# The last feed-forward tile in column halves, and inverse roots of the layer norms as a power on GpSimd

**Profiler page.** The page is one execution under the profiler, slowest core; times in us unless marked ns, Lnnn a source line. Parts: engine busy times, 40 slices in busy tenths (PEclk is TensorE's granted clock), DMA queues, the critical chain, the costliest instruction groups (busy, mean ns, idle before and its releaser), DMA issues.

```text
span 1283.6 us, 20121 instructions; the slowest of 8 cores (1280.4 to 1283.6 us)
## 1 busy us (share of the span) xinstructions
PE 1242.5 (97%) x6050; PEld 588.5 (46%) x6050; DVE 923.5 (72%) x2214; ACT 417.5 (33%) x579; POOL 171.5 (13%) x94
## 2 busy tenths in 40 slices
PE   3998999999999999999999999999998999999996
PEld 1443554554554644444444444444443444444442
DVE  4772697686886877876876786687668777877745
ACT  1321332332423423322422332231143344433442
POOL 2000200201001001001001001101212211322222
PEclk9999999999999999999999999999998999999998
DMA  9998503303313143033114303235962454433231
GB/s 174 195 173 141 183 16 83 132 9 83 116 34 123 42 99 115 9 100 121 44 36 113 107 9 99 91 76 88 208 166 103 132 129 133 133 130 117 83 132 65
DMA packets 95162, 132.93 MB, mean 104 GB/s; under 512 B 67520, under 2 KB 67520, under 8 KB 92240
## 3 DMA queue, kind: packets, MB, share of 16 engines
q1 hardware_dynamic: 91600, 107.54, 28.1%
q0 software_dynamic: 3168, 23.07, 10.8%
q10 hardware_dynamic: 288, 1.05, 0.3%
HBM read 96.48 MB, written 42.21 MB: 108 GB/s over the span
## 4 chain that ended last, share of the span: by engine, by line
PE 95%; DVE 3%; DMA 1%; issue 1%; another core or an unknown queue 0%; ACT 0%; POOL 0%; DVEq 0%; SPq 0%; ACTq 0%; POOLq 0%
PE ps_s L403 35%; PE ps_o L434 35%; PE ps_k L478 9%; PE ps_v L508 8%; PE ps_r L493 8%; PE ps_e L434 1%; DMA yb<-xin 1%; DVE xrT L808 1%; DVE zb L818 0%; DVE sto L665 0%; DVE sto L664 0%; PE ps_o L382 0%; POOL x1b L371 0%; DVE xkT L808 0%
## 5 line engine op out<-in xcount | busy, mean ns | idle before, releaser
L434 PE MATMUL ps_o<-V_sb,gT 128*128 128x512 bf16 x2048 | 446.8, 379 | 4.3 <-DMA V_sb<-vv 3.3
L403 PE MATMUL ps_s<-ln1T,K_sb 128*128 128x512 bf16 (+2 forms) x2304 | 446.2, 356 | 1.1 <-DVE ln1T L702 1.1
L403 PEld LDWEIGHTS ps_s<-ln1T,K_sb 128*128 128x128 bf16 x2304 | 225.7, 98 | 220.4 <-issue 4.0
L434 PEld LDWEIGHTS ps_o<-V_sb,gT 128*128 128x128 bf16 x2048 | 199.6, 98 | 244.1 <-issue 5.5
L567 ACT ACTIVATE gT<-ps_s 128x512 bf16<-128x512 f32 (+2 forms) x288 | 158.0, 550 | 264.1 <-PE ps_s L403 263.9
L755 DVE TENSOR_TENSOR tmp<-gT 128x512 f32<-128x512 bf16 (+2 forms) x279 | 185.0, 665 | 54.0 <-ACT gT L567 33.8
L356 POOL TENSOR_TENSOR yb<-yb,xr 128x1024 f32<-128x1024 f32 x33 | 79.2, 2399 | 800.9 <-ACT yb L543 800.9
L763 DVE TENSOR_TENSOR acc<-acc,tmp 128x512 f32<-128x512 f32 (+2 forms) x279 | 179.3, 643 | 1.3 <-DVE acc L763 0.5
L478 PE MATMUL ps_k<-xkT,Wk_sb 128*128 128x512 bf16 x512 | 114.8, 386 | 3.4 <-ACT rl L605 3.4
L493 PE MATMUL ps_r<-Wr_sb,xrT 128*128 128x512 bf16 x512 | 115.7, 379 | 0.0
L508 PE MATMUL ps_v<-Wv_sb,kaT 128*128 128x512 bf16 x512 | 115.7, 379 | 0.0
(11 more groups left out here) (94 smaller groups left out, 645.7 us busy)
## 6 DMA issues: line engine op xcount, KB each, us to landing
x1s<-yb SPq DMA_DIRECT2D x32, 512.0 KB, 2.9
x1b<-x1s SPq DMA_DIRECT2D x32, 512.0 KB, 3.2
out<-x1b SPq DMA_DIRECT2D x32, 512.0 KB, 2.6
xr<-xin SPq DMA_DIRECT2D x31, 512.0 KB, 4.6
xa<-xin SPq DMA_DIRECT2D x27, 512.0 KB, 5.7
ln2d<-ln2b SPq DMA_DIRECT2D x33, 256.0 KB, 2.3
K_sb<-kT POOLq DMA_DIRECT2D x8, 1024.0 KB, 35.8
V_sb<-vv POOLq DMA_DIRECT2D x8, 1024.0 KB, 83.2
```

Of the source, the lines that this page charges most:

```text
L403: i = pe.matmul(ps_s[use % 3][:, 0:COLS[c]], K_sb[:, o + d * 512:o + d * 512 + 128], ln1T[:, d * 512:d * 512 + COLS[c]], start=(d == 0), s ...
L434: i = pe.matmul(bank[:, h * 512:(h + 1) * 512], gT[:, s * 512 + o:s * 512 + o + 128], V_sb[:, s * D + h * 512:s * D + (h + 1) * 512], star ...
```

**Timings so far.**

| | before |
|---|---|
| median of 3 runs (lowest to highest) | 1286.09 us (1284.23 to 1286.64) |
| the profiled execution | 1284.64 us |
| its span on the slowest core, core 5 | 1283.6 us |
| TensorE matmul busy | 1242.5 us (97%) |
| VectorE busy | 923.5 us (72%) |
| ScalarE busy | 417.5 us (33%) |
| GpSimd busy | 171.5 us (13%) |
| chain that ended last | PE 95%, DVE 3%, DMA 1%, issue 1% |

**Reference program.**

```python
# layer norm without weights: (x - mean) / sqrt(var + 1e-5)
x = x + LN(attn(LN(x)))
x = x + LN(ffn(LN(x)))
def attn(x):        # keys, values: 4096 x 1024
    g = gelu(x @ keys.T)
    w = g / norm(g, axis=-1) * sqrt(4096)
    return w @ values
def ffn(x):         # x_prev: the row before
    xr = mu_r * x + (1 - mu_r) * x_prev
    xk = mu_k * x + (1 - mu_k) * x_prev
    return sigmoid(xr @ W_r.T) * (square(relu(xk @ W_k.T)) @ W_v.T)
```

**Patch.** Scale and bias of the layer norms behind the first chunk (of the attention's input, its output, the feed-forward's input and its output) are no longer worked out by seven or eight VectorE steps. VectorE stops at the variance plus epsilon; GpSimd raises it to the power -0.5 and makes the bias (`root`), in the order of the loop below. The last tile, u = 31, is worked by halves of its 1,024 columns: TensorE finishes `ps_v` one half after the other, VectorE gates and takes statistics half by half, then ScalarE scales the first half while VectorE scales the second and adds its residual in one instruction; VectorE then adds the residual of the first half, and ScalarE the bias of the second. SyncE's queue stores the first half, ScalarE's the second. GpSimd has no part in the last tile beyond the root.

```diff
+                    cols = slice(0, D if u < 31 else 512)
+                    sp.dma_start(out=out[u * 128:(u + 1) * 128, cols], in_=x1b[u % 4][:, cols]
...
+            def root(st, done, mask=None):
+                nonlocal roots
+                r, b = st[:, 20:21], st[:, 21:22]
+                pool.tensor_tensor(out=r, in0=st[:, 14:15], in1=half, op=ALU.pow
+                                   ).then_inc(s_root, 1)
+                roots += 1
+                pool.wait_ge(s_root, roots)
+                if mask is not None:
+                    pool.tensor_tensor(out=r, in0=r, in1=mask, op=ALU.mult).then_inc(s_root, 1)
+                    roots += 1
+                    pool.wait_ge(s_root, roots)
+                pool.tensor_scalar(out=b, in0=st[:, 12:13], scalar1=r, scalar2=-1.0,
+                                   op0=ALU.mult, op1=ALU.mult).then_inc(done, 1)
+
+            def ln1_root(c, i):
+                n = BASE[c] + i
+                pool.wait_ge(s_v1, n + 1 - 4)
+                root(st1[n % 2], s_ln1)
...
+            def out_root(u):
+                pool.wait_ge(s_vy, u + 1)
+                root(sto[u % 2], s_yst)
...
+            pool.wait_ge(s_half, 1)
+            for c in range(NCH):
+                if c > 0:
+                    attn_root(c - 1, NT[c - 1] - 1)
+                    if c == 1:
+                        ln2_root(0, 2)
+                    residual(BASE[c] - 1)
+                    ln2_root(c - 1, NT[c - 1] - 1)
+                if c == NCH - 1:
+                    load_weights()
+                if c == 0:
+                    for i in range(NT[1]):
+                        ln1_root(1, i)
+                    attn_root(0, 0)
+                    residual(0)
+                    attn_root(0, 1)
+                    residual(1)
+                    ln2_root(0, 0)
+                    attn_root(0, 2)
+                    residual(2)
+                    ln2_root(0, 1)
+                    continue
+                for w in range(NT[c]):
+                    if w >= 1:
+                        attn_root(c, w - 1)
+                    for i in ln1_during(c, w):
+                        ln1_root(c + 1, i)
+                    if w >= 1:
+                        residual(BASE[c] + w - 1)
+                        ln2_root(c, w - 1)
...
+            attn_root(NCH - 1, NT[-1] - 1)
+            residual(NTALL - 1)
+            ln2_root(NCH - 1, NT[-1] - 1)
             for u in range(32):
+                out_root(u)
+                if u == 31:
+                    continue
                 pool.wait_ge(s_x1b[u % 4], 16 * (u // 4 + 1))
                 pool.wait_ge(s_z, u + 1)
                 pool.tensor_tensor(out=x1b[u % 4], in0=x1b[u % 4], in1=zb[u % 2], op=ALU.add
...
+                    if u == 31:
+
+                        for h in range(2):
+                            for di in range(8):
+                                i = pe.matmul(ps_v[1][:, h * 512:(h + 1) * 512],
+                                              kaT[:, di, t * 128:(t + 1) * 128],
+                                              Wv_sb[:, di * D + h * 512:di * D + (h + 1) * 512],
+                                              start=(di == 0), stop=(di == 7))
+                            i.then_inc(p_v, 1)
+                        continue
...
-            ffn_rows(31)
+
+            st = sto[1]
+            act.wait_ge(s_yst, 32)
+            act.activation(out=zb[1][:, 0:512], in_=zb[1][:, 0:512], func=AF.Identity,
+                           bias=st[:, 21:22], scale=st[:, 20:21]).then_inc(s_z, 1)
+            act.wait_ge(s_last1, 1)
+            act.activation(out=x1b[3][:, 512:1024], in_=x1b[3][:, 512:1024], func=AF.Identity,
+                           bias=st[:, 21:22]).then_inc(s_last2, 1)
+            act.wait_ge(s_last2, 1)
+            act.dma_start(out=out[31 * 128:, 512:1024], in_=x1b[3][:, 512:1024]
+                          ).then_inc(s_end, 16)
+            act.wait_ge(s_end, 16)
...
-            def scale_bias(st, sem_done, mask=None):
...
-                dve.scalar_tensor_tensor(out=b, in0=st[:, 12:13], scalar=-1.0, in1=r,
-                                         op0=ALU.mult, op1=ALU.mult).then_inc(sem_done, 1)
...
                 moments(st, attn_bank(n))
-                stepped(dve.tensor_scalar(out=st[:, 14:15], in0=st[:, 13:14], scalar1=256.0,
-                                          scalar2=l2e[:, t:t + 1], op0=ALU.mult, op1=ALU.add))
-                scale_bias(st, s_post)
+                dve.tensor_scalar(out=st[:, 14:15], in0=st[:, 13:14], scalar1=l2e[:, t:t + 1],
+                                  scalar2=None, op0=ALU.add).then_inc(s_vp, 1)
...
-            gate(31)
+
+            st = sto[1]
+            dve.wait_ge(s_tanh, 32)
+            dve.wait_ge(s_out, 30)
+            for h in range(2):
+                cols = slice(h * 512, (h + 1) * 512)
+                dve.wait_ge(p_v, 32 + h)
+                stepped(dve.scalar_tensor_tensor(out=zb[1][:, cols], in0=tb[1][:, cols],
+                                                 scalar=1.0, in1=ps_v[1][:, cols],
+                                                 op0=ALU.add, op1=ALU.mult))
+                stepped(dve.bn_stats(st[:, 6 * h:6 * h + 6], zb[1][:, cols]))
+            stepped(dve.bn_aggr(st[:, 12:14], st[:, 0:12]))
+            dve.tensor_scalar(out=st[:, 14:15], in0=st[:, 13:14], scalar1=4 * EPS,
+                              scalar2=None, op0=ALU.add).then_inc(s_vy, 1)
+            dve.wait_ge(s_x1b[3], 16 * 8)
+            dve.wait_ge(s_yst, 32)
+            dve.scalar_tensor_tensor(out=x1b[3][:, 512:1024], in0=zb[1][:, 512:1024],
+                                     scalar=st[:, 20:21], in1=x1b[3][:, 512:1024],
+                                     op0=ALU.mult, op1=ALU.add).then_inc(s_last1, 1)
+            dve.wait_ge(s_z, 32)
+            dve.tensor_tensor(out=x1b[3][:, 0:512], in0=x1b[3][:, 0:512], in1=zb[1][:, 0:512],
+                              op=ALU.add).then_inc(s_out, 1)
```

More of the change, by code:

```diff
@@ L102, in build_program @@
         s_step = sem("dve_step")
+        s_v1, s_vp, s_v2, s_vy = (sem("ln1_var"), sem("attn_var"), sem("ln2_var"),
+                                  sem("out_var"))
+        s_half, s_root = sem("minus_half"), sem("pool_step")
         s_ln1, s_post, s_ln2 = sem("ln1_scale"), sem("attn_scale"), sem("ln2_scale")
@@ L106, in build_program @@
         s_y, s_yst = sem("gated"), sem("out_scale")
+        s_last1, s_last2, s_end = sem("last_scaled"), sem("last_rows"), sem("st_last")
         s_n1, s_gel, s_evt, s_yat, s_n2 = (sem("ln1_rows"), sem("gelu"), sem("transposed_out"),
@@ L123, in build_program @@
         sto = [sb(ctx, f"sto_{i}", [128, 24], F32) for i in range(2)]
+        half = sb(ctx, "half", [128, 1], F32)
         l2e = sb(ctx, "l2e", [128, 4], F32)
@@ L330, in sp_program @@
                     sp.wait_ge(s_out, u + 1)
-                    sp.dma_start(out=out[u * 128:(u + 1) * 128, :], in_=x1b[u % 4]
+                    cols = slice(0, D if u < 31 else 512)
+                    sp.dma_start(out=out[u * 128:(u + 1) * 128, cols], in_=x1b[u % 4][:, cols]
                                  ).then_inc(s_ost[u % 4], 16)
@@ L342, in pool_program @@
             pool.memset(ones, 1.0).then_inc(s_ones, 1)
+            pool.memset(half, -0.5).then_inc(s_half, 1)
             pool.wait_ge(s_xr[0], 16)
@@ L357, in residual @@
                                    ).then_inc(s_x1, 1)
[L359 to L367, removed]
+            roots = 0
@@ new lines, in ln1_root, with attn_root, ln2_root @@
+            def ln1_root(c, i):
+                n = BASE[c] + i
+                pool.wait_ge(s_v1, n + 1 - 4)
+                root(st1[n % 2], s_ln1)
+            def attn_root(c, t):
+                n = BASE[c] + t
+                pool.wait_ge(s_vp, n + 1)
+                root(stp[n % 2], s_post)
+            def ln2_root(c, t):
+                n = BASE[c] + t
+                pool.wait_ge(s_v2, n + 1)
+                if t >= TILES[c]:
+                    pool.wait_ge(s_msk, 16)
+                root(st2[n % 2], s_ln2, msk_sb[:, 0:1] if t >= TILES[c] else None)
@@ new lines, in out_root, with load_weights @@
+            def out_root(u):
+                pool.wait_ge(s_vy, u + 1)
+                root(sto[u % 2], s_yst)
+            def load_weights():
+                pool.wait_ge(p_s, NSB * NCH)
+                for name, dram, dst in (("k", wkT, Wk_sb), ("r", wrT, Wr_sb), ("v", wvT, Wv_sb)):
+                    for h in range(2):
+                        pool.dma_start(out=dst[:, h * 4096:(h + 1) * 4096],
+                                       in_=dram[h * 128:(h + 1) * 128, :]).then_inc(s_w[name][h], 16)
@@ L716, in ln1_stats @@
                 moments(st, ln1_x(c, i))
-                stepped(dve.tensor_scalar(out=st[:, 14:15], in0=st[:, 13:14], scalar1=EPS,
-                                          scalar2=256.0, op0=ALU.add, op1=ALU.mult))
-                scale_bias(st, s_ln1)
```

(9 more changed lines are left out.)

**Estimate beforehand.** TensorE, busy for 97% of the span, was taken to bound the kernel. Savings of 4.2 to 4.7 us behind the last matmul and about 0.5 us from a TensorE wait led to 1281.3 us, range 1278.8 to 1284.6.

**After the run.** Run time went down by 0.75%.

The changed kernel took 1276.23 us (median of 4 runs, 1275.57 to 1276.68) against 1286.32 us before (4 runs): ratio 0.9925, 95% interval 0.9907 to 0.9942, about 10 us faster.

The account below looks back on a forecast made before the run.

Parts of the forecast that it names:

- the tail: Serial work on one tile behind the last matmul, 12.2 us before; the change was to save 4.2 to 4.7 us.
- the term for that wait: Where the feed-forward part starts, TensorE waits 3.4 us behind a layer norm on ScalarE; a shorter root returns about 0.5.
- Most of the VectorE time that the change frees lies behind TensorE and buys nothing: Across the kernel: seven small VectorE steps per layer norm go, mostly without gain, as TensorE is busy 97% of the span.
- From the last matmul to the variance: In the tail: halving the 1.22 us gate saves 0.6 us, moving one of two statistics ahead saves 0.8.
- the half gate: In the tail: the gate of 1.22 us becomes a half of about 0.65 us, saving 0.6.
- The root: In the tail: two GpSimd operations of 1.0 to 1.5 us replace 2.0 us of small steps, saving 0.5 to 1.0.
- Scaling and adding: In the tail: scaling and residual add go from 3.7 to 1.4 us as half-width steps on two engines, saving 2.3.
- The store: At the end of the tail: keeps its 2.8 us, since two smaller transfers have the same latency.
- The fear of a slow power on GpSimd: In the tail: a root of 8 us adds 6 us against 3.7 saved by the halves, giving about 1289 us.

**Why the prediction was right in direction and wrong in size.**

The forecast was 1281.3 us, in a range of 1278.8 to 1284.6; measured were 1276.23. It gave the tail, the work behind the last matmul, 4.2 to 4.7 us and everything else about 0.5. The 3.95 us that the tail did give would alone have ended at about 1282.4 us, inside the range.

**The main cause.** With the inverse roots off VectorE, a stall of TensorE in the second feed-forward chunk is gone, and that gave 4.8 to 6.5 us of the 10, by core. TensorE had waited 3.4 us there and then run at a lower granted clock (0.50 from 982 to 987 us on the slowest core, 1.00 in front of the wait); the forecast saw next to nothing in it. With the roots moved and the last tile left at full width the kernel took 1280.32 us against 1286.7, without that wait on any core; with the last tile in halves and all roots left on VectorE it took 1283.8, with the wait on every core.

**The step that failed** is the term for that wait: "a shorter root may give back about 0.5 us"; with the lower clock behind it, it gave back 4.8 to 6.5. The forecast saw in the waits that a rectified block stood behind a layer norm on ScalarE, and priced only that root's own length. The norm was late because VectorE was late, by the sum over two tiles: 2.0 us of small steps for each, and about 2 us for each in mixes (VectorE's making of the next chunk's inputs) held up by a residual add on GpSimd. The forecast also put the wait at the start of the feed-forward part; the trace has it some 45 us further on, in the second chunk, where such lateness has had two tiles to grow.

**"Most of the VectorE time that the change frees lies behind TensorE and buys nothing"** holds for nearly the whole kernel, and fails in this one stage. In the first feed-forward chunk VectorE mixes the next chunk's inputs beside the gates. From the gate of tile 1 to that of tile 2 took 10.0 us (964.38 to 974.41): 5.3 of gate, statistics and root, 2.7 of mixes and 2.0 of collision between mix and add, against a cadence of 6.9 us of TensorE. After the change it is 3.3 and 2.7, and the collision is gone: 6.0. The small steps alone are not enough: with the residual adds of three tiles cut to 32 columns, and every root step still on VectorE, the wait was gone and the kernel took 1279.8 to 1281.3 us. They are what brings the collision: with the small steps put back beside the new root on GpSimd the collision came back, TensorE waited 3.0 and 3.6 us, and the time was 1285.13. So the steps put the mixes where the add falls, and steps and collision together made VectorE late enough. Whether collisions without the steps would do it, no run shows.

**The lower clock** had no term at all. Before, the second chunk lost 3.4 us to the wait and 1.5 to 3.1 more to the clock behind it, by core. Where the granted clock is 0.50, weight loads follow each other every 0.43 us; at 1.00 the 64 matmuls of a chunk's k take 13.8 us or 0.216 each: the two levels, 1.2 and 2.4 GHz. The Trainium skill (TensorE: Matmul & The Clock Gate, section "Back-to-back issue gap") has formulas for the gap of an isolated matmul that come to 0.427 and 0.216 us for 512 columns, and 0.131 us for a stream of weight loads and matmuls; the trace agrees with the first two, although it is such a stream. With the last tile in halves alone, two cores had the same wait and kept a clock of 1.00, and their chunk took 45.5 us against 46.7 to 47.9 on the other six; so most of the loss, 4.1 us, came without the clock.

**The tail** was right in mechanism and a little high: 12.2 us became 8.25, so 3.95 saved. From the last matmul to the variance 3.6 became 2.5 us, a saving of 1.1 where 1.4 had been forecast; the half gate took 0.69 and not 0.65, and the aggregation started 0.45 us after the statistics ended. The root took 1.23 us from variance to scale instead of 2.09, inside the forecast of 0.5 to 1.0 saved. Scaling and adding took 1.61 us instead of 3.72, against the 1.4 hoped for. The store kept its 2.8 us (2.75 before, 2.88 after).

**The fear of a slow power on GpSimd** didn't come true: 0.55 us for the power and 0.27 for the bias with nothing beside them.

**What to carry to other kernels.**

A single wait of TensorE in a stage of its own deserves to be followed back to the engine that is late there, and that engine's work per tile is to be added up against TensorE's cadence, with everything that holds it up; a change that frees a busy engine for two microseconds a tile can be worth nothing for a millisecond and six microseconds in one chunk. Price a wait of TensorE with the lower clock behind it: here 3.4 us of waiting cost 4.8 to 6.5, and 4.1 on two cores of a variant where the clock stayed up. And where VectorE has two operands in SBUF, look whether an elementwise operation of GpSimd falls beside it, before and after the change.

**What was not expected of the hardware.**

A mix on VectorE (two bf16 operands in SBUF) that starts beside GpSimd's f32 residual add ends about half a microsecond after the add does: 2.84 us instead of 0.74 (964.46 against 963.92 us before the change). The gate, which reads one operand from PSUM, ran beside the same add at its usual 1.22 us. The Trainium skill (SBUF — State Buffer, section "Who interferes with whom") says that a VectorE instruction with two SBUF inputs contends with a GpSimd instruction that reads SBUF, and that the ports they share are an exclusive lock; the trace agrees. The hold works both ways: beside mixes the power of the root took 0.92 us instead of 0.55 and the bias 0.80 instead of 0.27 (at 967.07 and 968.16 us after the change), which cost nothing here.

The clock didn't fall behind every wait. With the small steps put back, the first wait of 2.99 us on core 0 was followed by 5 us at 1.00 and the second, of 3.59 us some 7 us later, by 5 us at a mean of 0.66; on cores 1 and 5 of that run neither wait was followed by a lower clock. With the last tile in halves alone, the wait of 3.4 us was followed by a lower clock on six cores, and by 1.00 on two. So a wait of the same length in the same place can have either. What decides was not tried.
